# Router weights of four of eight units spread by DMA in the first mixture of experts

### What is the reference?

```python
def _moe(tokens, router_w, w1, b1, w2, b2):
    logits = tokens @ router_w.T
    rw, re = top_k(softmax(logits), 2)
    rw = rw / maximum(rw.sum(-1, keepdims=True), 1e-12)
    combine = zeros((N, 8)).at[arange(N)[:, None], re].set(rw)
    out = tokens
    for e in range(8):
        h = gelu(tokens @ w1[e] + b1[e], approximate=False)
        y = h @ w2[e] + b2[e]
        out = out + combine[:, e:e + 1] * y
    return out
h = h + _moe(_layernorm(h))
```

### What does the change do?

For units 4 to 7 the spread on TensorE is left out. ScalarE also copies the turned weights to `cT`, SyncE stores them to DRAM and reads them back with eight broadcast DMAs a group into `cM`, in two halves (units 4 and 5, units 6 and 7), and VectorE weighs those units from `cM` in SBUF. The layout of the weights' rows becomes that of the second mixture, so both use the same code in `weights`, with one more VectorE operation in this mixture. `add_chunk` of the first chunk stands ahead of the weighing of unit 6. Five pairs of semaphores elsewhere are merged, and the bias table's preparation is shorter.

```diff
@@ spread
                 if u == 0:
-                    pe.wait_ge(S("mct_ready"), g + 1)
-                if late(g, 1) or u >= 1:
+                    pe.wait_ge(S("mcx_ready"), g + 1)
+                if u >= 1:
                     pe.wait_ge(S("mhc_ready"), U * g + u)
+                elif late(g, 1):
+                    pe.wait_ge(S("mhc_ready"), U * (g - 1) + 4)
@@ mix1_pe, step
                 for v in range(U // 2):
-                    if v:
+                    if v in (1, 2):
                         spread(g, par, 2 * v - 1)
-                    elif late(g, 1):
-                        spread(g - 1, 1 - par, U - 1)
                     hidden(g, par, 2 * v)
                     hidden(g, par, 2 * v + 1)
-                    spread(g, par, 2 * v)
+                    if v < 2:
+                        spread(g, par, 2 * v)
                     if v == 0 and ahead is not None:
                         pe.wait_ge(S("mz_ready"), ahead + 1)
+                        pe.wait_ge(S("mct_ready"), g + 1)
                         turn(pe, "m", ahead, 1 - par, 0)
@@ weights
-            link(v.tensor_tensor(comb[:, :], lg[:, 2, :], lg[:, 3, :], ALU.add))
-            cj = comb[:, :].rearrange("p (j e) -> p j e", e=E).unsqueeze(2).to_broadcast([P, GT, 2, E])
-            cs = combS[:, :, :].rearrange("p j (r x e) -> p j r x e", r=2, x=2)
...
-            link(v.tensor_scalar(cs[:, :, :, 0, :], cj, 1.0, None, ALU.mult))
-            v.tensor_tensor(cs[:, :, :, 1, :], cj, cs[:, :, :, 0, :].bitcast(F32), ALU.subtract).then_inc(S(ph + "comb_ready"), 1)
+            cs = combS[:, :, :].rearrange("p (t q) x -> p t q x", t=TG)
+            cf = cs[:, :, 0].bitcast(F32)
+            c3 = lambda n: lg[:, n, :].rearrange("p (t x) -> p t x", t=TG)
+            link(v.tensor_tensor(cf, c3(2), c3(3), ALU.add))
+            link(v.tensor_scalar(cs[:, :, 2], cf, 1.0, None, ALU.mult))
+            v.tensor_tensor(cs[:, :, 1], cf, cs[:, :, 2].bitcast(F32), ALU.subtract)
+            v.tensor_tensor(cs[:, :, 3], cf, cs[:, :, 2].bitcast(F32), ALU.subtract).then_inc(S(ph + "comb_ready"), 1)
@@ weigh
                 v.wait_ge(S("mh_act"), U * g + u + 1)
-                v.wait_ge(S("mc_mm"), U * g + u + 1)
+                if u < 4:
+                    v.wait_ge(S("mc_mm"), 4 * g + u + 1)
+                    spread = ps[:, 4:6, 0:TW]
+                else:
+                    v.wait_ge(S("mcs_in%d" % (u // 2 - 2)), 64 * (g + 1))
+                    spread = cM[:, u - 4]
                 if late(g, 1) or u >= 4:
                     v.wait_ge(S("my_mm"), U * g + u - 3)
-                v.tensor_tensor(hc[:, u % 4], hact[:, u % 4], ps[:, 4:6, 0:TW], ALU.mult).then_inc(S("mhc_ready"), 1)
+                v.tensor_tensor(hc[:, u % 4], hact[:, u % 4], spread, ALU.mult).then_inc(S("mhc_ready"), 1)
@@ mix1_v, step
                     if k == 3:
                         next(wgt, None)
                         next(wgt, None)
+                        add_chunk(v, "m", g, 0)
                     weigh(g, 2 * k)
                     for _ in range((0, 5, 6, 0)[k]):
                         next(top, None)
-                    if k == 3:
-                        add_chunk(v, "m", g, 0)
@@ evac_comb
+            if late(g, 2):
+                s.wait_ge(S(ph + "ct_put"), 16 * (g - 1))
+            b = 2 if ph == "x" and g == 0 else bank[ph]
             if ph == "m":
-                s.activation(combT[:, par, :], ps[:, 7, 0:TW], ACT.Copy).then_inc(S("mct_ready"), 1)
...
+                s.activation(combT[:, par, :], ps[:, b, 0:TW], ACT.Copy).then_inc(S("mcx_ready"), 1)
+            s.activation(cT[:, par, :], ps[0:32, b, 0:TW], ACT.Copy).then_inc(S(ph + "ct_ready"), 1)
+            if ph == "x":
                 s.activation(combT[:, par, :], ps[:, b, 0:TW], ACT.Copy).then_inc(S("xcx_ready"), 1)
@@ SyncE
-            sp.wait_ge(S("attn_free"), 1)
+            def half_spread(g):
+
+                if g >= 2:
+                    sp.wait_ge(S("mcs_in1"), 64 * (g - 1))
+                sp.wait_ge(S("mct_ready"), g + 1)
+                sp.dma_start(cb_dram[g % 2].rearrange("b (e n) -> (b e) n", e=E), cT[:, g % 2, :]).then_inc(S("mct_put"), 16)
+                sp.wait_ge(S("mct_put"), 16 * (g + 1))
+                src = cb_dram[g % 2].rearrange("(h c) (q i j n) -> c q j i h n", c=2, q=2, i=2, j=2)
+                for q in range(2):
+                    if g == 0:
+                        sp.wait_ge(S("attn_free"), 1)
+                    else:
+                        sp.wait_ge(S("mhc_ready"), 8 * (g - 1) + 6 + 2 * q)
+                    for i in range(2):
+                        for j in range(2):
+                            sp.dma_start(cM[64 * j:64 * j + 64, 2 * q + i], src[1, q, j, i].partition_broadcast(64)).then_inc(S("mcs_in%d" % q), 16)
+
+            half_spread(0)
             tab_load(0, 0)
             tab_load(1, 1)
+            for g in range(1, NG):
+                half_spread(g)
```

More of the change, by code:

```diff
@@ L148, in build @@
         bias2 = sb("bias2", [P, 2, P], F32)
-        bias2H = sb("bias2H", [P, 2, P], F32R)
         bias2S = sb("bias2S", [P, 2, P], F32R)
@@ L216, in build @@
             rt = sb("rt", [P, 8, GT], F32, deep)
-            comb = sb("comb", [P, GT * E], F32, deep)
             ztm = sb("ztm", [P, 2, 2, TW], F32, deep)
@@ L220, in build @@
             combT = sb("combT", [P, 2, TW], F32R, deep)
+            cT = sb("cT", [32, 2, TW], F32, deep)
+            spreadS = ExitStack()
+            with spreadS:
+                cM = sb("cM", [P, 4, 2, TW], F32, spreadS)
             zt = sb("zt", [P, 2, 2, TW], F32, deep)
-            cT = sb("cT", [32, 2, TW], F32, deep)
             zc = sb("zc", [P, 6, TW], F32, deep)
@@ L273, in gram_pe @@
             pe.wait_ge(S("za_ready"), NG)
[L274 to L277, removed]
+            pe.wait_ge(S("gram_part"), 1)
+            pe.transpose(ps[:, 3, 0:P], upper[:, :], ident[:, :]).then_inc(S("gram_fix"), 1)
+            pe.wait_ge(S("gram_part"), 2)
+            pe.matmul(ps[:, 2, 0:256], betB[:, :, :].rearrange("p m d -> p (m d)"), tdiag[:, :, :].rearrange("p m n -> p (m n)"), start=True, stop=True).then_inc(S("gram_fix"), 1)
             pe.wait_ge(S("gram_out"), 1)
@@ L598, in mix1_pe @@
             steps(pe, step)
-            spread(NG - 1, (NG - 1) % 2, U - 1)
             for u in (U - 2, U - 1):
@@ L826, in attn_v @@
             v.wait_ge(S("gram_mm"), NG)
-            v.tensor_copy(upper[:, :], ps[:, 0, P:2 * P]).then_inc(S("upper_out"), 1)
+            v.tensor_copy(upper[:, :], ps[:, 0, P:2 * P]).then_inc(S("gram_part"), 1)
             link(v.tensor_scalar(tsum[:, 0:2], ps[:, 0:2, B * D], gcol, None, ALU.mult))
@@ L831, in attn_v @@
                 ins = v.tensor_scalar(tdiag[:, m, :], ident[:, :], tsum[:, m:m + 1], None, ALU.mult)
-            ins.then_inc(S("diag_ready"), 1)
+            ins.then_inc(S("gram_part"), 1)
             link(v.tensor_scalar(tsum[:, 4:6], tsum[:, 0:2], tsum[:, 2:3], None, ALU.add))
@@ L837, in attn_v @@
             v.scalar_tensor_tensor(gS[:, 1, 2:4], ps[:, 1, P:2 * P].rearrange("p (b d) -> p b d", b=2), gcol, gamma(2), ALU.mult, ALU.mult)
-            v.wait_ge(S("lower_mm"), 1)
+            v.wait_ge(S("gram_fix"), 1)
             link(v.scalar_tensor_tensor(gS[:, 1, 0:2], ps[:, 3, 0:P].rearrange("p (b d) -> p b d", b=2), gcol, gamma(2), ALU.mult, ALU.mult))
@@ L842, in attn_v @@
             link(ins)
-            v.wait_ge(S("cross_mm"), 1)
+            v.wait_ge(S("gram_fix"), 2)
             v.tensor_tensor(gramS[:, :, :], gramS[:, :, :], ps[:, 2, 0:256].unsqueeze(1).to_broadcast([P, 2, 256]), ALU.add).then_inc(S("gram_out"), 1)
@@ L931, in deep_prep_p @@
                 p.memset(desc[:, e:e + 1], float(E - e))
-            spots = ident[:, :].rearrange("p (h c y) -> p h c y", h=2, c=2)
+            spots = ident[:, :].rearrange("p (s b e) -> p s b e", s=4, b=B)
             for h in range(2):
-                ins = p.tensor_tensor(pickH[:, h], spots[:, h, :, 0:E], spots[:, h, :, E:2 * E], ALU.add)
+                ins = p.tensor_tensor(pickH[:, h], spots[:, 2 * h, 2 * h:2 * h + 2], spots[:, 2 * h + 1, 2 * h:2 * h + 2], ALU.add)
             link(ins)
@@ L942, in deep_prep_p @@
             p.wait_ge(S("gw1_in"), 16 * 2)
-            p.tensor_tensor(gw1x[:, :], gw1x[:, :], gw1[:, :], ALU.add).then_inc(S("w1_p"), 1)
-            p.tensor_scalar(b1row[:, :], b1row[:, :], 1.0 / D, 0.0, ALU.mult, ALU.add).then_inc(S("w1_p"), 1)
-            p.wait_ge(S("w1_p"), 2)
+            link(p.tensor_tensor(gw1x[:, :], gw1x[:, :], gw1[:, :], ALU.add))
+            link(p.tensor_scalar(b1row[:, :], b1row[:, :], 1.0 / D, 0.0, ALU.mult, ALU.add))
             p.tensor_tensor(gw1x[:, :], gw1x[:, :], b1row[:, :], ALU.add)
[L947 to L951, removed]
+            link(p.tensor_copy(bias2S[:, :, :], bias2[:, :, :]))
+            link(p.tensor_tensor(bias2S[0:64, :, :], bias2[0:64, :, :], bias2S[0:64, :, :].bitcast(F32), ALU.subtract))
```

(14 more changed lines are left out.)

### Where does the old version spend its time?

The page is one execution under the profiler, slowest core; times in us unless marked ns, Lnnn a source line. Parts: engine busy times, 40 slices in busy tenths (PEclk is TensorE's granted clock), DMA queues, the critical chain, the costliest instruction groups (busy, mean ns, idle before and its releaser), DMA issues. The chain is left out here.

```text
span 1112.3 us, 18194 instructions
## 1 busy us (share of the span) xinstructions
PE 969.1 (87%) x7254; PEld 571.7 (51%) x7254; DVE 724.5 (65%) x1368; ACT 440.6 (40%) x645; POOL 252.4 (23%) x172
## 2 busy tenths in 40 slices
PE   3859966899999979999998799999589999999996
PEld 0313355577767645454443577777444444444442
DVE  2958787744445466767677488888656666666652
ACT  1010145233333344454543222323155656666653
POOL 1000054063443440000001144444322111211100
PEclk8889989899999989999999899999889999999999
DMA  6959030000000000000000000000156555585653
GB/s 142 220 106 213 2 90 1 3 2 1 1 1 1 1 29 1 1 1 1 1 1 1 15 29 16 29 29 15 27 127 140 124 125 119 127 182 115 134 126 89
DMA packets 39938, 66.32 MB, mean 60 GB/s; under 512 B 28304, under 2 KB 30448, under 8 KB 37936
## 3 DMA queue, kind: packets, MB, share of 16 engines
q1 hardware_dynamic: 39414, 64.59, 25.9%
q10 hardware_dynamic: 378, 0.52, 0.2%
q0 software_dynamic: 64, 0.07, 0.0%
HBM read 59.77 MB, written 5.36 MB: 59 GB/s over the span
## 5 line engine op out<-in xcount | busy, mean ns | idle before, releaser
L427 POOL TENSOR_TENSOR ln_rs<-ln_ve,nhalf 128x12 f32<-128x12 f32 x44 | 100.6, 2286 | 320.9 <-DVE ln_ve L384 218.9
L1367 ACT ACTIVATE hc<-ps 128x768 f32<-128x768 f32 x176 | 133.0, 807 | 78.6 <-PE ps L615 78.3
L615 PE MATMUL ps<-zc,gw1x 64*64 64x384 f32 x1408 | 132.9, 493 | 9.4 <-DVE zc L1088 9.4
L626 PE MATMUL ps<-hc,gw 64*64 64x384 f32 x1408 | 129.2, 482 | 0.0
L1088 DVE SCALAR_TENSOR_TENSOR zc<-ztm,cS 128x768 f32<-128x768 f32 x88 | 99.3, 1144 | 44.2 <-DMA cS<-router_weights 41.0
L1037 DVE TENSOR_TENSOR hc<-hact,ps 128x768 f32<-128x768 f32 x88 | 83.8, 953 | 57.0 <-PE ps L551 36.6
L890 DVE TENSOR_TENSOR zs<-sig,ps 128x768 f32<-128x768 f32 x44 | 41.9, 954 | 84.7 <-PE ps L325 67.9
L1333 ACT ACTIVATE hact<-ps,fb 128x768 f32<-128x768 f32 x88 | 74.5, 897 | 56.8 <-PE ps L541 56.8
L626 PEld LDWEIGHTS ps<-hc,gw 64*64 64x64 f32 x1408 | 53.9, 133 | 59.6 <-issue 54.9
L615 PEld LDWEIGHTS ps<-zc,gw1x 64*64 64x64 f32 x1408 | 50.0, 133 | 61.1 <-issue 58.5
L452 POOL TENSOR_TENSOR lnbuf<-hid,ln_mean 128x768 f32<-128x768 f32 x21 | 31.6, 1504 | 201.1 <-DVE ln_mean L440 200.9
(11 more groups left out here) (240 smaller groups left out, 1724.8 us busy)
## 6 DMA issues: line engine op xcount, KB each, us to landing
cS<-router_weights SPq DMA_DIRECT2D x88, 384.0 KB, 8.7
rowsA<-in_x_rows_dram SPq DMA_DIRECT2D x16, 528.0 KB, 14.8
rowsB<-in_x_rows_dram SPq DMA_DIRECT2D x8, 528.0 KB, 12.8
tabc<-in_tables_dram SPq DMA_DIRECT2D x11, 384.0 KB, 2.9
out_dram<-hid SPq DMA_DIRECT2D x8, 384.0 KB, 10.9
xch<-in_x_dram SPq DMA_DIRECT2D x4, 512.0 KB, 8.7
lnbuf<-in_x_dram SPq DMA_DIRECT2D x2, 1024.0 KB, 28.2
out_dram<-hid SPq DMA_DIRECT2D x4, 256.0 KB, 3.7
```

The lines of the kernel that those rows point to most:

```text
L427: p.tensor_tensor(ln_rs[:, par], ln_ve[:, par], nhalf[:, :], ALU.pow).then_inc(S(ph + "rs_ready"), 1)
L615: mm = pe.matmul(ps[half[f], 2 * (u % 2) + h, 0:TW], gw1x[half[h], P * e + 64 * f:P * e + 64 * f + 64], zc[half[h], k, :], start=True, sto ...
L626: mm = pe.matmul(ps[half[h], ZX + r, 0:TW], gw2[half[r], e, :], hc[half[r], u % 4, h, :], start=(e == 0), stop=(e == 7), skip_group_check= ...
L1367: s.activation(hc[:, u % 4], ps[:, b:b + 2, 0:TW], ACT.Relu).then_inc(S("xh_act"), 1)
```

### What were the times without the change?

| | |
|---|---|
| time, median of 3 | 1115.61 us (1109.55 to 1115.82) |
| profiled execution | 1114.08 us, span 1112.3 us |
| TensorE busy, whole span | 969.1 us (87%) |
| VectorE busy, whole span | 724.5 us (65%) |
| ScalarE busy, whole span | 440.6 us (40%) |
| 510 to 540 us (first mixture): TensorE, VectorE, ScalarE busy | 28.60, 18.93, 14.51 us of 30 |
| granted TensorE clock, 510 to 540 us | 1.00 |

### Faster or slower?

The kernel now needs 1.0% less time.

The changed kernel takes 1102.81 us in the median (1099.27 to 1104.57, 4 runs), beside 1114.94 us for the kernel before (1109.55 to 1115.82, 4 runs): a ratio of 0.9896, 95% interval 0.986 to 0.9932. It is 12.1 us faster, inside the range and beyond the 1107 us that was forecast. Its profiled execution took 1104.57 us, span 1102.6 us.

What follows compares the result with a forecast made beforehand. Each first-mixture step was bound by TensorE up to unit 3's spread, then VectorE. Gains of 0.7 and 0.3 us, less under 0.1, made 0.9 a step, 10 us in 11 steps; less 2 us stalls: 1107 us, range 1091 to 1126.

Steps and rivals of the forecast that it cites:

- the chain: First mixture, unit 3's spread to the router weights' turn: unit 6's 0.95 us weighing leaves VectorE's path, about 0.7 us a step.
- The further small VectorE operation: One more VectorE operation in each step of the first mixture, costing under 0.1 us.
- the work of the spreads of units 4 to 6: Second half of a first-mixture step: these TensorE spreads, 0.44 us each, lie beside VectorE's work, so less gain was expected.
- the 1088 to 1096 us: Kernel time if all 19 us of TensorE's time, 44 spreads of 0.44 us, came off the end; less gain was expected.
- TensorE's own finish: End of a first-mixture step: returns some of the 0.95 us from moving unit 6's weighing, leaving about 0.7 us.
- the head of the step: Start of the next first-mixture step: unit 7's spread no longer stands ahead of it, about 0.3 us more gain.
- the DMA's stall: First mixture, before unit 4's weighing: new DMA path needs 13.2 us against about 13.0, stalling some steps, about 2 us total.
- the broadcast: Part of the new DMA path before unit 4's weighing: taken to be like the second mixture's, 8.7 us in the median.
- The rival of 1145 us: Broadcasts land at 12.9 us, each step stalls 4 us on VectorE, time near 1145 us; slower by over 1%: chance 0.26.
- 10 less 2: Whole first mixture: 0.9 us a step, 10 us in 11 steps, less about 2 us of DMA stalls.

### Why was the prediction right, and where it was off?

**The main cause.** The step of the first mixture went from 19.07 to 17.90 us because VectorE's chain, which sets the end of a step, lost the weighing of unit 6, and because TensorE no longer stood in the way of that. Neither half does it alone. With the addition to `hid` moved ahead of that weighing and all eight spreads left on TensorE (the move alone), a step took 18.61 us and the kernel 1110.83 us (ratio 0.9963). With units 4 to 7 weighed from the DMA's broadcasts and the addition at its old place (the DMA part alone), a step took 18.76 us where the clock held, and the kernel 1116.3 us (1.0015). Both together gave 1102.81 us (0.9896).

**Right: the chain.** The forecast said that from the spread of unit 3 on VectorE works without a gap up to the addition for which the turn of the router weights waits, and that moving a 0.95 us weighing behind the addition gives about 0.7 us a step. That stretch went from 8.63 to 7.82 us, 0.81 us. The further small VectorE operation, forecast at under 0.1 us, cost about 0.04: with the addition at its old place, unit 4's weighing and the addition start 4.89 us apart in the kernel before and 4.93 us with the DMA part.

**Right: the work of the spreads of units 4 to 6 is worth nothing by itself.** The forecast put them beside VectorE's chain. With those 33 spreads done again on TensorE in the changed kernel, and read by nobody, a step took 17.89 us and the whole 1104.74 us (0.9898 beside 0.9896); only the last step paid, 1.0 us. So the 1088 to 1096 us that the forecast named for all of TensorE's freed time were not to be had. (19 us off 1115 give the 1096; how 1088 was reached the forecast does not say.)

**Missed: what the DMA takes off in the second half of a step is a wait, not work.** In the kernel before all spreads go through the same two PSUM banks, so each waits until the unit before has been weighed. With the move alone the spread of unit 5 still waited 0.62 us for the weighing of unit 4, TensorE became the last to arrive at the turn, and the step took 18.61 us. The forecast said that TensorE's own finish would return some of the moved weighing's 0.95 us. That is this wait, but it was booked as a correction of the move, when in fact 0.36 us of the chain's gain hung on the DMA part (from the weighing of unit 3 to the turn: 525.57 - 518.05 = 7.52 us with the move alone, 527.04 - 519.88 = 7.16 us in the changed kernel).

**Right in sum, half right in reason: the head of the step.** About 0.3 us was forecast for the spread of unit 7. The stretch shortened by 0.35 us, but that spread done again on TensorE lengthened a step by only 0.16 us. The rest was probably again a wait through the shared banks: the next group's first spread, which before came 0.15 us behind the weighing of unit 7, no longer waits for it. No run takes that wait away alone. Chain and head together, a step gained 1.17 us where 0.9 was forecast.

**Mis-sized: the DMA's stall.** The forecast added up 13.2 us from the turn of the weights to their landing for unit 4 (1 us of ScalarE copies, 1.5 for the store, 2 for the issues, 8.7 for the broadcast), against 13.0 us until unit 4 is weighed, and set 2 us aside for stalls. The copies took 0.85 us (509.72 to 510.57) and four issues 2.56 us, half of the 5.12 us of all eight. The term that was wrong is the broadcast: the 8.7 us were the second mixture's with 384 KB, and the new ones carry 192 KB and landed in 4.4 us in the median, 6.4 at most. The issues began at 512.18, so the first four, which carry units 4 and 5, were out by about 514.7 and in by about 519.1, an estimate with the median landing; unit 4 was weighed at 522.37. No weighing waited for a DMA. The rival of 1145 us needed landings of 12.9 us.

**Missed: the first and the last step.** All 11 steps were counted alike. In the last, which has no router weights to turn, TensorE had waited up to 2.58 us in front of a spread while VectorE weighed the unit before and worked on the next stage's norms, and its clock had then been at 0.50 for about 3 us (605.5 to 608.4 us); without those spreads the step took 21.62 us in place of 25.28, 3.7 us less and not 0.9. In the first, TensorE's wait before the turn grew from 1.36 to 2.86 us, the granted clock fell (0.86 in the mean of the step), and the step took 20.50 us in place of 19.07; in all five profiled kernels with the DMA part this step took over 20 us. From the traces: eight steps at 1.17 us are 9.4 us, the first takes back 1.4, the last gives 3.7 and the stretch before the first turn 1.7 (24.5 to 22.8 us): 13.4 us. The forecast had 10 less 2. The 1.7 us can hardly be counted as the change's: in that stretch TensorE ran at half clock for about 6.8 us in the kernel before and 3.4 in the changed one, which alone is worth 1.7 us; and with the move alone, where it was 3.4 us too, the stretch took 22.0 us.

**Luck.** The total came within 4.2 us of the 1107 forecast partly because misses offset each other: the mixture gained 13.4 us and not 8, and in the profiled executions 3.5 us of that were lost ahead of it.

**Missed altogether: the clock as a price of idle time.** With the DMA part alone TensorE waited 1.92 us in each step; in the profiled execution the clock fell after the first four of eight such waits, and the step behind it took 20.34 us in place of 18.76. Giving TensorE 33 spreads of useless work in that kernel brought the wait to 1.2 us, kept the clock at 1.00 from the second step on and made it 4.4 us faster (1116.3 to 1111.87 us). So the move did two things: it shortened the chain, and it kept TensorE's wait, with its own work gone, at 1.05 us, after which no fall of the clock was seen. In the profiles, the first mixture took 222.7 us with the DMA part alone and 208.0 us with both; of the 14.6 us between them, 6.9 are the shorter chain (eight steps at 0.86 us) and 6.3 the four falls.

What stays open: the first mixture began 3.5 us later in the profiled execution of the changed kernel, 2.6 us of it already at 150 us, in the stage before, whose signals alone were touched. The other profiles lean to the change as the reason, but don't settle it: it began at 390.8 and 391.5 us in the two kernels without the merged signals, at 394.3 to 394.8 us in four with them, and at 392.3 us in a fifth. The effect of the merged signals and of the shorter bias preparation was not measured by itself. Nor do the runs say why the clock fell after some waits of 1.92 us and not after others.

### What carries over to other kernels?

Where work is taken off a busy engine, ask what the work waited for and who waited for it: here the time of the four spreads was nearly worthless and their waits through a shared pair of banks were not. Two edits that each free a different engine at the same meeting point have to be priced together; alone they gave 4 us and nothing, together 12. And TensorE may lose its clock when taking work off it leaves it waiting for another engine, as it did here at 1.92 us a step; the second edit, which shortens the wait, can be what makes the first one pay.

### What did the runs show of the hardware?

TensorE's clock fell after waits that are a small part of a step. With a wait of 1.92 us in each step of 18.76 us, TensorE otherwise busy, the granted clock over a step was 0.92 in some steps and 1.00 in others, the waits before them alike; 0.92 is a mean of time at 2.4 GHz (granted clock 1.00) and time at 1.2 GHz (0.50, as from 502 to 505 us in one of them), and such a step took 1.58 us more. In these steps the clock fell about 1 to 1.5 us after TensorE had started again, not in the wait; behind the wait of 2.86 us in the changed kernel's first step it had fallen before the turn, which took 0.90 us in place of 0.55. Waits of 1.05 and 1.2 us left it at 1.00 in every step from the second on. The Trainium skill, "TensorE: Matmul & The Clock Gate", Part 1, says that the array's clock is halved when TensorE has been idle; this case's rows agree in kind, at the waits named.

A broadcast of half the size landed in half the time: 4.4 us for 192 KB, 8.7 us for 384 KB, both in the median and both issued in rows by SyncE from the same DRAM tensor. They ran in different stages, beside different other traffic, so the runs don't show that the size alone made the difference.
